# Transposing two pairs a batch as 32x32 blocks on VectorE and moving the blocks by DMA, in a fused attention layer

**Profile.** The page is one execution under the profiler, slowest core; times in us unless marked ns, Lnnn a source line. Parts: engine busy times, 40 slices in busy tenths (PEclk is TensorE's granted clock), DMA queues, the critical chain, the costliest instruction groups (busy, mean ns, idle before and its releaser), DMA issues.

```text
span 459.0 us, 11022 instructions
## 1 busy us (share of the span) xinstructions
PE 429.5 (94%) x4468; PEld 391.9 (85%) x4468; DVE 304.4 (66%) x563; ACT 323.2 (70%) x606; POOL 37.7 (8%) x45
## 2 busy tenths in 40 slices
PE   3999698999998999999999999999999999999876
PEld 2788697999898999999999998999998897786565
DVE  5556556686665775777576757675767478766774
ACT  2737879678865887688768876887688656674343
POOL 3097200000000000000000000000000012110200
PEclk9999999999998999999999999999999999999989
DMA  8589939940898059906990699069936960000001
GB/s 252 177 195 271 229 78 224 264 101 1 181 245 204 2 126 256 232 18 138 255 234 5 146 243 230 13 137 255 241 91 143 222 157 2 1 1 1 1 2 46
DMA packets 36033, 64.52 MB, mean 141 GB/s; under 512 B 5064, under 2 KB 29264, under 8 KB 35984
## 3 DMA queue, kind: packets, MB, share of 16 engines
q1 hardware_dynamic: 35040, 61.46, 55.8%
q0 software_dynamic: 944, 2.37, 1.9%
HBM read 21.62 MB, written 2.62 MB: 53 GB/s over the span
## 4 chain that ended last, share of the span: by engine, by line
PE 69%; DMA 12%; SPq 10%; DVE 3%; ACT 3%; issue 2%; DVEq 0%
PE ring L1009 23%; PE ring L997 16%; PE ring L1203 8%; SPq L432 8%; PE score_banks L1070 7%; DMA context<-in_ctx_dram 7%; PE ring L1026 4%; DMA k_stack<-keysT 4%; PE score_banks L1002 4%; PE ring L1002 3%; PE ring L1116 1%; ACT probs L622 1%; ACT keysT L616 1%; DMA context<-in_L_ffn_W_k_dram 1%; DVE keysT L891 1%
## 5 line engine op out<-in xcount | busy, mean ns | idle before, releaser
L600 ACT ACTIVATE probsT<-ring 128x512 f32<-128x512 f32 (+2 forms) x257 | 122.6, 519 | 61.7 <-PE ring L997 58.7
L899 DVE CUSTOM_DVE_ANT_0 probs<-score_banks,mask_add 128x1608 f32<-128x1608 f32 x64 | 117.1, 1830 | 17.3 <-PE score_banks L1070 16.6
L997 PE MATMUL ring<-cst,probs 128*128 128x128 f32 x842 | 114.9, 276 | 3.4 <-ACT probs L622 1.6
L622 ACT ACTIVATE probs<-probs,xmin 128x1608 f32<-128x1608 f32 x64 | 105.0, 1640 | 14.8 <-DVE xmin L899 13.8
L997 PEld LDWEIGHTS ring<-cst,probs 128*128 128x128 f32 x842 | 93.1, 141 | 12.0 <-issue 4.9
L891 DVE SCALAR_TENSOR_TENSOR keysT<-ring,cols,keysT 128x402 fp32r<-128x402 f32 x64 | 39.4, 633 | 42.2 <-ACT keysT L616 41.7
L1070 PE MATMUL score_banks<-k_stack,q_stack 96*128 96x512 f32 (+1 forms) x256 | 61.0, 360 | 5.7 <-DMA k_stack<-keysT 5.3
L1009 PE MATMUL ring<-wv_hi,ctxT_hi 128*128 128x256 f32 x208 | 62.6, 301 | 0.0
L1009 PE MATMUL ring<-wv_lo,ctxT_hi 128*128 128x256 f32 x208 | 59.1, 284 | 0.0
L1009 PE MATMUL ring<-wv_hi,ctxT_lo 128*128 128x256 f32 x208 | 58.8, 283 | 0.0
L1070 PEld LDWEIGHTS score_banks<-k_stack,q_stack 96*128 96x128 f32 x256 | 43.6, 189 | 13.5 <-issue 6.9
(11 more groups left out here) (182 smaller groups left out, 470.3 us busy)
## 6 DMA issues: line engine op xcount, KB each, us to landing
k_stack<-keysT SPq DMA_DIRECT2D x192, 201.0 KB, 4.6
context<-in_ctx_dram SPq DMA_DIRECT2D x7, 1536.0 KB
q_stack<-q_pairs SPq DMA_DIRECT2D x45, 64.0 KB, 4.9
mask_b<-in_mask_BxSxS_bf_dram SPq DMA_DIRECT2D x16, 100.1 KB, 5.2
context<-in_ctx_dram SPq DMA_DIRECT2D x3, 512.0 KB, 7.3
q_pairs<-spare POOLq DMA_DIRECT2D x2, 448.0 KB, 6.8
q_pairs<-probsT POOLq DMA_DIRECT2D x2, 448.0 KB, 8.6
context<-in_ctx_dram SPq DMA_DIRECT2D x8, 65.0 KB
```

The costliest lines, as they stand in the source:

```text
L600: return nc.scalar.activation(dst, src, ACT.Copy)
L622: nc.scalar.activation(probs[:, g % 2, 0:KS], probs[:, g % 2, 0:KS], ACT.Exp, bias=xmin[:, g % 2:g % 2 + 1], scale=-1.0, accum_out=psums[: ...
L899: nc.vector.tensor_tensor_reduce(out=probs[:, g % 2, 0:KS], in0=scores_flat[:, 0:KS], in1=mask_add[:, :], scale=1.0, scalar=3.0e38, op0=AL ...
L997: last = nc.tensor.transpose(dst[0:width, n * P:n * P + rows], src, ident[0:rows, 0:rows])
```

**Old kernel.**

| what | before |
|---|---|
| time, median of 3 runs | 457.86 us (456.1 to 460.8) |
| the profiled execution: its time, its span | 460.82 us, 459.0 us |
| granted TensorE clock, mean | 0.992 of full speed |
| PE busy (matmul) | 429.5 us, 94% |
| PEld busy (weight load) | 391.9 us, 85% |
| DVE busy | 304.4 us, 66% |
| ACT busy | 323.2 us, 70% |
| POOL busy | 37.7 us, 8% |
| DMA moved | 64.52 MB |

**Computes.**

```python
x = x + xattn(layernorm(x), ctx, mask, Wq, bq, Wk, bk, Wv, bv, Wo, bo)   # 16 heads of 16, keys and values from ctx
x = x + attn(layernorm(x), ...)                                        # self-attention over the 64 tokens
x = x + ffn(layernorm(x), W_r, W_k, W_v, mu_r, mu_k)                   # sigmoid(xr Wr) * (relu(xk Wk)^2 Wv)

# xattn, for each batch b and head h:
q = (tgt @ Wq + bq) / sqrt(16);  k = memory @ Wk + bk;  v = memory @ Wv + bv
scores = q k^T                      # 64 x 1601
attn = softmax(where(mask, -1e18, scores))
out = (attn v, heads joined) @ Wo + bo
```

**Patch.** In the middle batches, pairs 0 and 4 (turns 0 and 4 of WORK) are no longer transposed on TensorE. A new item W stands in place of their P0 to P3: VectorE transposes the 128x1664 matrix as 4 x 52 blocks of 32x32 within themselves, writing them into `blocks` (in `spare`) grouped by the place they go to, and GpSimd issues 16 transfers of 32 partitions x 416 elements each, which put the blocks in the right partitions of `probsT`. Before the first, GpSimd waits for the product of the four pairs ahead (it frees the slot). The product reads such a slot in another order of columns. The second W waits for the transfers of the first, since `blocks` is a single buffer. The order of the other items in WORK changes too. As `spare` is now occupied until the last move, the weights of the layer's second part are loaded later: one into `context`, six into the first half of `keysT` once its stacking for the last batch is done; WORK_LAST is reordered for it, and each weight gets a semaphore of its own.

```diff
--- before.py
+++ after.py
@@ -106,20 +106,20 @@
         "S P0 M P1 P2 P3 E",
     )
     WORK = turns_of(
-        "J7 T S M A P0 P1 E V0 P2 P3",
-        "S P0 P1 M P2 E V2 P3 V1",
-        "S M P0 P1 P2 C1 V4 E C0 P3 V3",
-        "V6 S M P0 R P1 P2 P3 C2 V5 E",
-        "S T M C5 C3 C6 E A P0 C4 P1 P2 P3",
-        "S M P0 P1 K0 E K2 K1 K3 P2 P3",
-        "S P0 P1 M N K4 E R K5 K6 P2 P3",
-        "S P0 M P1 P2 P3 E",
+        "J7 S M W T E A V0 V3",
+        "S P0 P1 P2 P3 M V2 E V1",
+        "S P0 M P1 P2 C0 C1 V6 V4 E P3",
+        "S P0 R P1 M P2 C2 C4 V5 E P3",
+        "S M C6 C3 T W E A C5",
+        "S M P0 P1 P2 K0 E K1 K2 K3 P3",
+        "S P0 M P1 P2 N K6 E K4 K5 P3",
+        "P0 S M P1 P2 R P3 E",
     )
     WORK_LAST = turns_of(
-        "w1 T J7 A P0 S P1 w0 M y0 E V6 w5 P2 P3 y1",
-        "S P0 M P1 w4 P2 E y2 P3",
-        "V0 S h2 M P0 w2 P1 P2 w3 P3 V3 V5 E V4 V1 x0",
-        "S R P0 x1 M q0 P1 P2 P3 E",
+        "T J7 A P0 S P1 M y0 E V6 P2 V0 P3 y1",
+        "S P0 M P1 V3 P2 E y2 P3 w5",
+        "V5 S h2 M P0 w1 P1 P2 w0 P3 w2 E V4 V1 x0",
+        "S R P0 x1 M q0 w4 P1 P2 w3 P3 E",
         "S w6 v0 k0 M V2 b0 a0 T E q1 A k1 P0 P1 P2 P3",
         "S M P0 x2 P1 c0 E a1 P2 P3",
         "S M d0 q2 E P0 o0 P1 P2 k2 P3",
@@ -144,7 +144,10 @@
     PLAN = list(plan())
     EARLY = TJ - 1
     HEADS = "ab"
-    NO_BANK = "SMENRhik"
+    NO_BANK = "SMENRWhik"
+    MOVE = {item: n for n, item in enumerate((b, g) for b, g, kind, n in PLAN if kind == "W")}
+    BLK, NB = 32, P // 32
+    MOVED = 16 * NB * NB
 
     def use_key(b, g, kind, n):
 
@@ -247,6 +250,8 @@
         q_pair = part(flat_pT, 2560, DH, B, 2, LQ)
         q_pair_hi = part(flat_s, 0, DH, B, 2, LQ)
         q_pair_lo = part(flat_pT, 4608, DH, B, 2, LQ)
+
+        blocks = spare[:, 0:KPAD]
         Q_TILE, Q_LO_TILE = 2560 // (KT * P), 4608 // (KT * P)
 
 
@@ -274,7 +279,7 @@
         q_first_loaded = sem("q_first_loaded")
         q_second_loaded = sem("q_second_loaded")
         stacked = [sem(f"stacked{g}") for g in range(G)]
-        tail_w_loaded = [sem(f"tail_w_loaded{n}") for n in range(3)]
+        tail_w_loaded = [sem(f"tail_w_loaded{n}") for n in range(7)]
         out_stored = sem("out_stored")
 
         dve_step = sem("dve_step")
@@ -295,6 +300,8 @@
         scores_ready = sem("scores_ready")
         masked_ready = sem("masked_ready")
         probs_ready = sem("probs_ready")
+        blocks_ready = sem("blocks_ready")
+        blocks_moved = sem("blocks_moved")
         recip_step = sem("recip_step")
         pair_recip_ready = sem("pair_recip_ready")
         attended_ready = sem("attended_ready")
@@ -304,14 +311,13 @@
         tail_banks = [score_banks[:, n, :] for n in range(4)] + [r[:, :] for r in ring_banks]
         tring = Ring(tail_banks, [sem(f"tfilled{n}") for n in range(8)], [sem(f"tfreed{n}") for n in range(8)])
         AT_DIAG = 3 * EARLY * D
-        W_PARTS = [range(0, 4), range(4, 6), range(6, NW)]
-
-        def w_part(n):
-            return next(i for i, ws in enumerate(W_PARTS) if n in ws)
+        W_PLACE = [0, DH * D, 2 * DH * D, 2 * KS, 2 * KS + 2 * DH * D, 4 * DH * D + EARLY * D, 2 * KS + DH * D]
+        IN_KEYS = (0, 1, 2, 3, 6, 4)
+        IN_CONTEXT = 5
 
         def w_nat(n):
 
-            return part((flat_s, flat_c, flat_k)[w_part(n)], (n * DH * D, (n % 4 + 4) * DH * D, AT_DIAG)[w_part(n)], DH, D)
+            return part(flat_c if n == IN_CONTEXT else flat_k, W_PLACE[n], DH, D)
 
         def wT(n):
             return part(flat_c, n * DH * D, DH, D) if n < 4 else part(flat_s, (n - 4) * DH * D, DH, D)
@@ -394,6 +400,15 @@
         max2 = sb("max2", [P, TJ, DH, HH], F32)
         recip2 = sb("recip2", [P, TJ, H], F32)
 
+        def moved_T(slot):
+
+            return probsT[:, slot].rearrange("p t c -> p (t c)").rearrange("p (r f) -> p r f", r=NB)
+
+        def load_late_w(eng, n):
+            w = (sWq, sWk, sWv, sWo, fWr, fWk, fWv)[n]
+            w = w.rearrange("h d e -> (h d) e") if len(w.shape) == 3 else w
+            eng.dma_start(w_nat(n), w.rearrange("(t p) n -> p t n", p=P)).then_inc(tail_w_loaded[n], 16)
+
         def load_context(eng, b):
 
             src = ctx[b]
@@ -441,11 +456,6 @@
                                  ctx[0, tiles[0] * P:full * P, :].rearrange("(t p) d -> p t d", p=P)).then_inc(piece_loaded[n], 16)
                 if full <= tiles[-1]:
                     sp.dma_start(context[0:KTAIL, KT - 1, :], ctx[0, (KT - 1) * P:LK, :]).then_inc(piece_loaded[n], 16)
-
-            def load_late_w(n):
-                w = (sWq, sWk, sWv, sWo, fWr, fWk, fWv)[n]
-                w = w.rearrange("h d e -> (h d) e") if len(w.shape) == 3 else w
-                sp.dma_start(w_nat(n), w.rearrange("(t p) n -> p t n", p=P)).then_inc(tail_w_loaded[w_part(n)], 16)
 
             def load_w(n, w):
                 sp.dma_start(w_raw[:, n], w.rearrange("(t p) n -> p t n", p=P)).then_inc(w_loaded[n], 16)
@@ -484,9 +494,6 @@
             sp.wait_ge(q_lo_stored, 32)
 
             for b in range(LAST):
-                if b == LAST - 1:
-                    for n in W_PARTS[0]:
-                        load_late_w(n)
                 sp.wait_ge(mask_ready, b + 1)
                 load_mask(b + 1)
                 sp.wait_ge(scores_ready, b * G + G // 2)
@@ -498,17 +505,16 @@
                 if b + 2 < B:
                     load_context(sp, b + 2)
                 else:
-                    for n in W_PARTS[1]:
-                        load_late_w(n)
+                    load_late_w(sp, IN_CONTEXT)
+                    for g in range(4):
+                        sp.wait_ge(stacked[g], stackings(g, LAST))
+                    for n in IN_KEYS:
+                        load_late_w(sp, n)
                 sp.wait_ge(scores_ready, b * G + G)
                 load_q(b + 1, 1)
                 ring.wait_taken(sp, [USE["K", b + 1, NCH + n] for n in range(NCH)])
                 stack_keys(1)
 
-            for g in range(G):
-                sp.wait_ge(stacked[g], stackings(g, LAST))
-            for n in W_PARTS[2]:
-                load_late_w(n)
             out_t = out.rearrange("(j b) q d -> (b q) j d", b=2)
             for j in range(TJ):
 
@@ -570,6 +576,16 @@
                 nc.gpsimd.tensor_tensor(xres[:, j, :], xres[:, j, :], bo_row[:, :], ALU.add).then_inc(bo_added, 1)
 
 
+            for (b, g), n in MOVE.items():
+                pool.wait_ge(blocks_ready, n + 1)
+
+                ring.wait_filled(pool, USE["A", (b * G + g) // 4 - 1])
+                for r in range(NB):
+                    for s in range(NB):
+                        pool.dma_start(moved_T(g % 4)[s * BLK:(s + 1) * BLK, r],
+                                       blocks[r * BLK:(r + 1) * BLK, s * KPAD // NB:(s + 1) * KPAD // NB])\
+                            .then_inc(blocks_moved, 16)
+
             def add_bias(j):
 
                 pool.wait_ge(xn2_ready, j + 1)
@@ -581,7 +597,7 @@
 
                 wait_read(pool, ("q", j))
                 if j == 0:
-                    wait_weights(pool, 6)
+                    wait_weights(pool, 3, 6)
                 wait_before(pool, "b", j)
                 if j == EARLY:
                     pool.wait_ge(attended_ready, 2 * B)
@@ -631,7 +647,8 @@
                 bank, freed = at.bank(u), at.freed[u % at.n]
                 if stage == "w":
                     if j >= 4:
-                        wait_weights(act, j - 4)
+
+                        act.wait_ge(blocks_moved, MOVED * len(MOVE))
                     if j == 0:
 
                         for n in range(NC):
@@ -642,6 +659,7 @@
 
                         for g in range(G):
                             act.wait_ge(stacked[g], stackings(g, LAST))
+                        wait_weights(act, 0, 1)
                     copy(xnT2(j).rearrange("p t c -> p (t c)"), bank[:, 0:D]).then_inc(freed, 1)
                 elif stage == "q":
                     for n, dst in enumerate((q2T, k2T)):
@@ -652,7 +670,7 @@
                     last.then_inc(freed, 1)
                 elif stage == "v":
                     if j == 0:
-                        wait_weights(act, 3)
+                        act.wait_ge(blocks_moved, MOVED * len(MOVE))
                     wait_before(act, "o", j)
                     for h2 in range(2):
                         last = nc.scalar.activation(
@@ -719,7 +737,7 @@
                 if kind == "E":
                     exps(b * G + g + 1)
                     continue
-                if kind in "SMNRAV":
+                if kind in "SMNRAVW":
                     continue
                 if kind.islower():
                     tail_part(kind, n)
@@ -798,8 +816,6 @@
                 if stage in "hi":
                     tiles = norm_tiles(stage, j)
                     wait_read(dve, *(("y" if stage == "h" else "z", n) for n in tiles))
-                    if stage == "h" and tiles[0] == 0:
-                        wait_weights(dve, 4, 5)
```

(37 more changed lines are left out.)

**Forecast.** The prediction took TensorE to bound the middle batches, where the change acts. From 457.9 us it took 17.4 us for removed transposes and added 6 us for DMA contention, giving 446.5 us, range 438 to 457 us.

**After the run.** The kernel now needs 1.1% less time.

| what | before | after |
|---|---|---|
| time, median of 20 runs each | 460.89 us (456.1 to 463.58) | 457.57 us (451.35 to 465.24) |
| ratio after to before | | 0.9892, 95% interval 0.9856 to 0.9927 |
| span of the profiled execution | 459.0 us | 454.1 us |
| PE busy | 429.5 us | 417.7 us |
| DVE busy | 304.4 us | 320.9 us |

By the ratio the change makes the kernel faster by 1.1%, about 5 us; by the two medians of the table it is 3.3 us, a ratio of 0.993. The forecast was 11.4 us.

A forecast was written before the change was run, and what follows sets the result against it.

The forecast's parts named there:

- 12 x 1.45 = 17.4 us leave the path: Six middle batches: removing 13 TensorE transposes, 1.45 us on the chain, for each of 12 pairs saves 17.4 us.
- Contention: about 1 us a batch, 6 us: Middle batches: moved blocks add 1.7 MB a batch to DMA engines where key stacks load, costing 6 us in all.
- The late weights load where nothing waits for them: 0: Late weights: their later loading was claimed to make nothing wait, at a cost of 0.
- The product is four turns behind, so mostly nothing waits: Middle batches: blocks arrive some 18 us after the start, the product needing them is about 22 us behind; mostly no wait.
- The rival that I named: Middle batches: issue and landing outgrow four turns, TensorE waits about 3 us before 12 products, near 476 us; slower by over 1%: 0.11.

**Why the prediction was wrong.**

The prediction was 446.5 us, 0.975 of the 457.9 us it started from; the kernel takes 457.57 us, 0.989 of before. The direction was right and the size was over twice the real one.

**The main cause.** The transposes did leave the path: TensorE's busy time in the six middle batches fell by 15.8 us. Of that the kernel kept about 5, because two costs came with it. One was forecast, at 6 us: contention of the moved blocks with the other transfers. They raise the share of the DMA engines in the middle batches from 0.67 to 0.82, and TensorE's idle time there from 5.2 to 9.0 us. With the same transfers cut to 1/13 of their bytes, the idle time was 4.1 us, the middle stretch 5.4 us shorter, and the kernel at 0.967 of before. The other was put at nothing, and is the step that failed: the last batch. The new place of the late weights with the order that came with it, alone and with no block moved, made the kernel slower by 0.7% (interval 0.2 to 1.1%), about 3.2 us; the trace of the changed kernel has 4.8 us more from the first mask pass of the last batch to the end. The middle batches themselves came out as forecast in that trace, 12.0 us shorter against 17.4 - 6 = 11.4. That is partly luck, since another execution with the same code in the middle was only 6.9 us shorter there.

**"12 x 1.45 = 17.4 us leave the path": nearly right.** A run of 13 transposes on the chain takes 1.45 us, before and after. Taking them away took 1.32 to 1.39 us of busy time a pair, 15.8 to 16.7 us in all; why it is not 1.45 was not tested (within a batch they come in four groups between other matmuls). With the transfers cut to 1/13 of their bytes the middle stretch was 17.4 us shorter than before, idle time included. With the transposes simply left out of the kernel before, in its own order and with nothing put in their place, the stretch was 14.8 us shorter and the kernel took 449.37 us, 0.975 of before, a gain of 11.6 us: at the shorter batch the next context, which comes by DMA, is late five times, and TensorE's waits for it go from 2.9 to 5.7 us. So in that order even the bare removal is worth only what I forecast for the whole. TensorE was busy 98% of the middle stretch, but it was not alone as a bound.

**"Contention: about 1 us a batch, 6 us": right in kind, in size perhaps too small.** The traces give 5.4 us between full and thin transfers, but a second trace with full transfers had a middle stretch 5.1 us longer, 10.6 us above the thin one. The ratios, 0.9892 to 0.9674, give about 10 us, and the medians of all runs, 0.993 to 0.975, about 8 us. All of them have the same sign; with few runs the size stays open between 5 and 10 us. The place was right: TensorE waits for key stacks, 1.6 us in all before and 4.1 us after, though never over 0.9 us at once. The Trainium skill says it as a rule: "DMA: Bandwidth & Descriptors", section "Issuing engines are not separate DMA queues", has transfers of SyncE, ScalarE and GpSimd on the same 16 engines. By that rule, the trace agrees: the blocks are issued by GpSimd alone, whose queue had 1.9% of the engines' time before and 11.1% after, and it is SyncE's stacks and contexts that TensorE waits for, 4.1 and 2.4 us.

**"The late weights load where nothing waits for them: 0": wrong, and the step that missed.** In the kernel before, four of them are loaded into `spare` before the last stacks, at about 328 us in the trace, and TensorE transposes the first at the start of the last batch. `spare` now holds the blocks, so six weights wait until the first half of the keys is stacked; they are issued from 352 us on. With the last batch's old order put back, TensorE stood 10.2 us for the first of them and the kernel took 467.6 us, 1.4% over before. The new order avoids that wait by doing the value products earlier. They used to lie behind the layer norm of the second part, where VectorE works on a chain of small instructions (of 0.16 to 0.17 us each, most of them); now two groups of them are left there instead of four. The turn with the layer norm takes 11.78 us instead of 10.35, and TensorE then waits 1.5 us for VectorE's mask pass and 0.8 us for ScalarE. The windows of the changed kernel show it, the turn ahead, the turn of the idle time and the turn after (columns: PE, PEld, DVE, ACT, POOL busy, granted clock, DMA share, GB/s):

```profile
357.00:368.78 11.78, 11.78 (x99) 11.48 (x98) 8.60 (x30) 7.38 (x14) 0.91 (x2) 1.00 1.05 262
368.78:372.82 4.04, 1.74 (x10) 1.18 (x9) 3.41 (x7) 2.00 (x3) 1.34 (x2) 0.95 0.17 38
372.82:382.10 9.28, 9.28 (x66) 8.02 (x65) 5.11 (x11) 5.62 (x11) 2.07 (x2) 0.84 0.00 0
```

The longer turn is mostly work that other turns have lost: the first four turns of the last batch together take 29.52 us against 28.48. The 4.8 us are 1.0 us there, 2.0 us in the next turn (9.28 us against 7.29), 0.6 us in the two after it and 1.15 us in the rest.

**The clock.** After 1.74 us of work in 4.04, TensorE runs the next 9.28 us at a granted clock of 0.84, a mix of its two levels of 1.2 and 2.4 GHz. In the run with thin transfers the same turn has the same idle time, the clock stays at 1.00, and the turn after it takes 7.68 us. So the fall costs 1.6 us when it comes, and the idle time does not always bring it. A second fall stands near the end of the kernel, in code that the change does not touch, where TensorE had been busy 1.41 and 1.80 us of 3.00 (the changed kernel, columns as above):

```profile
430.00:433.00 3.00, 1.41 (x36) 1.12 (x34) 2.58 (x16) 0.94 (x2) 0.00 (x0) 1.00 0.00 0
433.00:436.00 3.00, 1.80 (x7) 1.22 (x8) 2.18 (x8) 2.20 (x9) 0.00 (x0) 0.64 0.00 0
436.00:439.00 3.00, 3.00 (x12) 2.64 (x11) 2.20 (x8) 0.60 (x3) 0.00 (x0) 0.50 0.00 0
439.00:442.00 3.00, 3.00 (x17) 2.65 (x17) 2.17 (x13) 1.01 (x4) 0.00 (x0) 0.73 0.00 0
```

From the last mask pass on, this kernel takes 57.5 us, the kernel before 56.4 with a shorter fall, and the run with thin transfers 55.35 us with none. So of the 4.8 us about 1.6 + 1.15 = 2.75 go with the clock, and about 2 with the new order itself. With the clock at 1.00 throughout, the run with thin transfers has its whole last batch in 107.0 us, 1.0 over before. Whether the new order makes the falls more frequent, or the traces happened to catch them, is not shown: the first fall came in two of three traces with it.

**"The product is four turns behind, so mostly nothing waits": right.** GpSimd needs 7.8 us for 16 issues, not 11, and in 12 products TensorE waited once for the blocks, 1.3 us. The rival that I named, a wait of 3 us before each product and 476 us, did not come about. VectorE took its 12 passes of 1.90 us without delay to TensorE that the waits show.

The sum by the traces: -15.8 (transposes) + 3.8 (idle time in the middle) + 4.8 (last batch, clock included) = -7.2 us, and +2.3 us of chance in the first batch make the -4.9 of these two executions. How the 4.8 us split between the order and the clock over many runs stays open; the nine runs of the kernel with the late part alone put both together at 3.2 us. Of the 6.4 us by which the gain fell short of 11.4, that leaves about 3 us, which a contention of 8 to 10 us in place of 6 would fill.

**What to carry to other kernels.**

When an engine is busy 98% of a stretch and the DMA engines 67%, work taken off the engine may be worth its time only until transfers are late: leave the work out with nothing in its place, once, in the old order and in the new, before building what is to replace it. Price moved bytes by the transfers that already end ahead of the bound engine, not by the engine that issues them. And when a change takes over a buffer, look up what was in it before: its new place can force an order of work, and a layer norm that ran under matmuls comes out into the open.

**What the runs showed that I had not expected.**

- The bare removal of 16.7 us of TensorE's busy time gave 14.8 us in the middle stretch and 11.6 us by the ratio, though no other engine was busy over 78% of that stretch (ScalarE's 215.39 us in 277.56 before). TensorE's waits for contexts doubled to 5.7 us.
- GpSimd issues a transfer in 0.50 us, at a steady 7.8 us for 16, while the DMA share is 0.82. SyncE's issues of key stacks range from 0.59 to about 1 us on the chain in both kernels; their median was 0.87 us before and 0.96 us after.
- Idle time of some 2.3 us in one turn of 4.04 us was followed by a clock of 0.84 and 0.85 in two kernels and by 1.00 in a third.
- The middle stretch of two traces with the same code there differed by 5.1 us with the moved blocks on the DMA engines (265.57 and 270.71 us); two traces without moves and with the order of before differed by 0.7 us (277.56 and 276.89).
